# Residual on TensorE, gates by a negated maximum, high weight halves by a casting DMA, key and value expansion on GpSimd

## The edit

- **Residual.** Before, VectorE made x1 = x + gate * attention from the bank. After, ScalarE scales `wo` and the bias `bo` by the gate once, TensorE adds x to the bank by a product with the f32 identity, and ScalarE copies the bank to x1.
- **Gates.** For the logits of the first two batches the gate bias is added by TensorE; VectorE takes the maximum of the bank, negated, and ScalarE makes the exponential with it as its bias, one instruction for each of four tiles. For the first batch it accumulates the sums too. Before, VectorE added the bias, took the maximum, subtracted it and, for the sums, reduced.
- **High weight halves.** ScalarE's 17 copies to f16 are gone. GpSimd issues three DMAs that load the same weights from memory a second time and cast them; its first low half waits for all three.
- **Expansion.** GpSimd makes the expanded high keys of batches 2 and 3 and the expanded values of batches 1 to 3. Before, VectorE did.
- **Order.** On VectorE the shift of the scores no longer waits behind the residual in steps without moments.

```diff
                     th, tl = cols(xt_hi, b * TPB + t), cols(xt_lo, b * TPB + t)
-                    nc.tensor.matmul(out, th, gw_hi[:, :], start=True, stop=False)
+                    if soon(n):
+                        nc.tensor.matmul(out, bo_pick[:, :], bo_rows[:, DIM:DIM + EXPERTS], start=True, stop=False)
+                    nc.tensor.matmul(out, th, gw_hi[:, :], start=not soon(n), stop=False)
...
-                    pe.wait_ge(vbd_step, t.batch + 3)
+                    pe.wait_ge(vbd_step, 3)
+                    if t.batch >= 1:
+                        pe.wait_ge(vbd_rest, 1)
...
-                nc.tensor.matmul(bank[6][:, 0:DIM], bo_pick[:, :], bo_rows[:, :], start=True, stop=False)
+                nc.tensor.matmul(bank[6][:, 0:DIM], bo_pick[:, :], bo_rows[:, 0:DIM], start=True, stop=False)
+                nc.tensor.matmul(bank[6][:, 0:DIM], ident, cols(x, t.n), start=False, stop=False)
...
+                if not t.after(1):
+                    pe.wait_ge(wo_gated, 1)
...
-                    pe.wait_ge(logit_step, (CW_NORM - BATCHES) * 2 + 1)
+                    pe.wait_ge(exp_ready, CW_NORM - BATCHES + 1)
...
-            nc.scalar.activation(bo_rows[:, :], rows[0:2 * KEYS, ROW_BO:ROW_BO + DIM], ACT.Copy).then_inc(bo_hi_ready, 1)
+            act.wait_ge(gates_ready, 1)
+            bo_own = rows[0:2 * KEYS, ROW_BO:ROW_BO + DIM]
+            nc.scalar.activation(bo_own, bo_own, ACT.Copy, scale=gates[0:2 * KEYS, 0:1]).then_inc(bo_gated, 1)
+            nc.scalar.activation(a("wo"), a("wo"), ACT.Copy, scale=gates[:, 0:1]).then_inc(wo_gated, 1)
+            act.wait_ge(bo_gated, 1)
+            nc.scalar.activation(bo_rows[:, :], rows[0:2 * KEYS, ROW_BO:ROW_BO + DIM + EXPERTS], ACT.Copy).then_inc(bo_hi_ready, 1)
...
-            def weights_hi(c, r):
-                j = unit_split_at(c, r)
-                if j is None:
-                    return
-                if isinstance(j, int) and j == 0:
-                    act.wait_ge(first_w_loaded, 48)
-                if isinstance(j, int) and j == FIRST_UNITS:
-                    act.wait_ge(w_loaded, 48)
-                nc.scalar.activation(unit_weights(w_hi, j), unit_weights(w_raw, j), ACT.Copy).then_inc(w_hi_ready, 1)
...
-                nc.scalar.activation(cols(expd, b, TE), logit_of(n), ACT.Exp).then_inc(exp_ready, 1)
+                if late_norm(n):
+                    nc.scalar.activation(cols(expd, b, TE), logit_of(n), ACT.Exp).then_inc(exp_ready, 1)
+                    return
+                for t in range(TPB):
+                    ins = nc.scalar.activation(cols(expd, b * TPB + t, EXPERTS), cols(product_bank(n), t, EXPERTS), ACT.Exp,
+                                               bias=cols(lmax, t, 1), accum_out=cols(lsum, t, 1) if b == 0 else None)
+                ins.then_inc(exp_ready, 1)
...
+            def residual_copy(t):
+                if not t.exists:
+                    return
+                act.wait_ge(attn_psum, t.n + 1)
+                nc.scalar.activation(cols(x1, t.n), bank[6][:, 0:DIM], ACT.Copy).then_inc(x1_ready, 1)
...
                 prob_t_copy(Tile(c, r, -1))
+                residual_copy(Tile(c, r, -3))
                 if (c, r) == CW_AT:
                     first_cw_t_copy()
...
-            KEYS_AT = {(FIRST_C, 3): 1, (0, 3): 2, (1, 3): 3}
+            KEYS_AT = {(FIRST_C, 3): 1}
...
-            def residual(t):
-
-                if not t.exists:
-                    return
-                dve.wait_ge(attn_psum, t.n + 1)
-                nc.vector.scalar_tensor_tensor(cols(x1, t.n), bank[6][:, 0:DIM], gates[:, 0:1], cols(x, t.n),
-                                               ALU.mult, ALU.add).then_inc(x1_ready, 1)
...
+            def logits_negated_maximum(n):
+                b = n - BATCHES
+                dve.wait_ge(logit_psum, b + 1)
+                if b >= 1:
+                    dve.wait_ge(exp_ready, b)
+                nc.vector.tensor_reduce(lmax[:, :], product_bank(n)[:, 0:TE].rearrange("p (t e) -> p t e", t=TPB), AXX,
+                                        ALU.max, negate=True).then_inc(logit_ready, 1)
...
-                nc.vector.tensor_reduce(lsum[:, 0:nt], ex, AXX, ALU.add).then_inc(lsum_ready, 1)
-                dve.wait_ge(lsum_ready, item + 1)
+                if item >= 1:
+                    nc.vector.tensor_reduce(lsum[:, 0:nt], ex, AXX, ALU.add).then_inc(lsum_ready, 1)
+                    dve.wait_ge(lsum_ready, item)
...
                 score_maximum(Tile(c, r, 0))
-                residual(Tile(c, r, -3))
+                if moments_of is None:
+                    shift_scores(Tile(c, r, 0))
                 residual_wait(Tile(c, r, -3))
                 if moments_of is None:
-                    shift_scores(Tile(c, r, 0))
                     run_routes(ROUTE, c, r, (2,))
...
-                    logits_biased(n)
-                    logits_maximum(n)
-                    logits_shifted(n)
+                    logits_negated_maximum(n)
...
-                if (c, r) == VALUES_AT:
-                    values_apart(1, BATCHES - 1)
...
-                pool.wait_ge(w_hi_ready, j + 1)
+                if j == 0:
+                    pool.wait_ge(first_w_loaded, 48)
+                    pool.wait_ge(w_hi_loaded, 48)
+                if j == FIRST_UNITS:
+                    pool.wait_ge(w_loaded, 48)
...
+            CAST_AT, VALUES_AT = (FIRST_C, 3), (0, 2)
+
+            def load_w_hi():
+                for k, w_d in enumerate((w1_d, w3_d, w2_d)):
+                    pool.dma_start(w_hi[:, k * FW:(k + 1) * FW], w_d).then_inc(w_hi_loaded, 16)
+
+            def keys_hi_apart(b):
+                pool.wait_ge(kbd_hi_ready, b)
+                nc.gpsimd.tensor_tensor(
+                    heads(cols(kbd_hi, b, HK)), over_heads(cols(k_hi, b, KEYS)), per_head(a("head_of_row"), KEYS), ALU.mult)\
+                    .then_inc(kbd_hi_ready, 1)
+
+            def values_apart():
+                n = (BATCHES - 1) * CHUNKS
+                v = span(v_rep, DIM, (BATCHES - 1) * DIM).rearrange("p (n h d) -> p n h d", n=n, h=HPC)
+                own = a("head_of_key").unsqueeze(1).unsqueeze(3).to_broadcast([P, n, HPC, HD])
+                v_heads = v_bd[:, :, :].rearrange("p n (h d) -> p n h d", h=HPC)
+                pool.wait_ge(vbd_step, 3)
+                nc.gpsimd.tensor_tensor(v_heads[:, CHUNKS:CHUNKS + n, :, 0:HD], v, own, ALU.mult).then_inc(vbd_rest, 1)
...
                     keys_lo_apart(KEYS_AT[c, r])
+                    if KEYS_AT[c, r] >= 2:
+                        keys_hi_apart(KEYS_AT[c, r])
+                if (c, r) == CAST_AT:
+                    load_w_hi()
+                if (c, r) == VALUES_AT:
+                    values_apart()
```

More of the change, by code:

```diff
@@ L111, in program @@
         ident16 = sb("ident16", [P, P], F16)
-        bo_rows, bo_pick = sb("bo_rows", [2 * KEYS, DIM], F16), sb("bo_pick", [2 * KEYS, P], F16)
+        bo_rows, bo_pick = sb("bo_rows", [2 * KEYS, DIM + EXPERTS], F16), sb("bo_pick", [2 * KEYS, P], F16)
         bound = sb("bound", [P, TILES * KEYS], F32)
@@ L179, in program @@
             sem("k_psum"), sem("v_psum"), sem("k_step"), sem("kbd_hi_ready"), sem("kbd_lo_ready"))
+        vbd_rest = sem("vbd_rest")
         vbd_step, open_ready, bound_ready, presets = sem("vbd_step"), sem("open_ready"), sem("bound_ready"), sem("presets")
@@ L182, in program @@
             sem("masked_ready"), sem("ident16_ready"), sem("side_hi_ready"), sem("side_lo_ready"))
+        wo_gated, bo_gated = sem("wo_gated"), sem("bo_gated")
         pick_cleared, bo_pick_ready, bo_hi_ready, bo_ready = (
             sem("pick_cleared"), sem("bo_pick_ready"), sem("bo_hi_ready"), sem("bo_ready"))
-        w_hi_ready, w_split = sem("w_hi_ready"), sem("w_split")
+        w_hi_loaded, w_split = sem("w_hi_loaded"), sem("w_split")
         eps_ready, neg_mean_ready = sem("eps_ready"), sem("neg_mean_ready")
@@ L312, in late_norm, with soon @@
             return isinstance(n, int) and n >= LAST_NORM - 1
+        def soon(n):
+            return not late_norm(n)
         HALVED = [0, 2 * BATCHES - 2, 2 * BATCHES - 1]
@@ L509, in norm_transpose @@
                 if isinstance(n, int) and n == LAST_NORM:
-                    pe.wait_ge(logit_step, (n - BATCHES - 1) * 2 + 1)
+                    pe.wait_ge(logit_step, 1)
                 for t in range(TPB):
@@ L911, in step @@
                 transpose_of, shift_of = norm_at(c, r, TRANSPOSE), norm_at(c, r, SHIFT)
-                if transpose_of is None:
-                    weights_hi(c, r)
-                elif not runs_out:
+                if transpose_of is not None and not runs_out:
                     copy_hi(transpose_of)
@@ L974, in h_hi_halves @@
                         .then_inc(h_hi_ready, 1)
-            WEIGHTS_HI_AT = {(0, 2): 1, (0, 4): 2, (1, 2): 3}
             def y_copy(b):
@@ L996, in chunk @@
                             copy_hi(LAST_NORM - 1)
```

(15 more changed lines are left out.)

## What the kernel has to compute

```python
x = x + tanh(g_xattn[0]) * xattn(layernorm(x), ctx, ctx, mask, fside)   # softmax(q k / sqrt(8), masked, + fside) v, then @ Wo.T + bo
x = x + tanh(g_ffn[0]) * ffn(layernorm(x))

def ffn(x):
    scores = softmax(x @ gw + gb)                # 32 experts in 8 groups of 4
    # group score: sum of its top 2; keep 4 groups, then the top 4 experts of them
    cw = zeros(T, 32); cw[t, indices] = scores[t, indices]
    y = sum over e of cw[:, e:e+1] * ((silu(x @ w1[e] + b1[e]) * (x @ w3[e] + b3[e])) @ w2[e] + b2[e])
    return y + (silu(x @ sw1 + sb1) * (x @ sw3 + sb3)) @ sw2 + sb2
```

## Where the time went without the edit

| what | us |
|---|---|
| median of 3 runs | 235.77 (234.34 to 236.3) |
| the profiled execution | 236.32, span 234.5 |
| TensorE busy | 211.9 (90%) |
| VectorE busy | 187.0 (80%) |
| GpSimd busy | 157.7 (67%) |
| ScalarE busy | 150.7 (64%) |

### Its profile

The page is one execution under the profiler, slowest core; times in us unless marked ns, Lnnn a source line. Parts: engine busy times, 40 slices in busy tenths (PEclk is TensorE's granted clock), DMA queues, the critical chain, the costliest instruction groups (busy, mean ns, idle before and its releaser), DMA issues.

```text
span 234.5 us, 4169 instructions
## 1 busy us (share of the span) xinstructions
PE 211.9 (90%) x1120; PEld 113.0 (48%) x1120; DVE 187.0 (80%) x487; ACT 150.7 (64%) x283; POOL 157.7 (67%) x211
## 2 busy tenths in 40 slices
PE   6758879999599789799999899999999999999983
PEld 2524556667377564344544354444454444444431
DVE  4567979997999987799985889976889876768771
ACT  3347466787365768567779676676666766676661
POOL 1678995998578336889654877666685666555561
PEclk9999979999979999999999999999999999999999
DMA  5895000000000067557045585254585354477301
GB/s 174 292 421 240 1 3 0 3 3 0 0 4 0 13 177 160 112 103 167 1 136 121 114 182 137 45 131 124 119 179 151 86 155 111 99 176 163 107 0 45
DMA packets 12360, 24.92 MB, mean 106 GB/s; under 512 B 1234, under 2 KB 2228, under 8 KB 12340
## 3 DMA queue, kind: packets, MB, share of 16 engines
q1 hardware_dynamic: 12340, 24.69, 40.6%
HBM read 23.38 MB, written 1.31 MB: 105 GB/s over the span
## 4 chain that ended last, share of the span: by engine, by line
PE 46%; POOL 11%; issue 5%; DVE 3%; ACT 2%; POOLq 0%; DVEq 0%; ACTq 0%
PE bank L481 15%; PE bank L482 14%; PE bank L483 14%; POOL side_lo L1599 7%; POOL w_lo L1490 2%; PE bank L589 1%; PE bank L718 1%; ACT L946 1%; ACT prob_t L849 1%; DVE smax L1187 0%; POOL rstd L1455 0%; PE bank L617 0%; ACT xn L794 0%; DVE score L1196 0%; DVE bank L1181 0%
## 5 line engine op out<-in xcount | busy, mean ns | idle before, releaser
L1599 POOL TENSOR_TENSOR side_lo<-prob_t,side_hi 128x512 f16<-128x512 f32 x67 | 77.6, 1159 | 42.1 <-ACT side_hi L965 41.1
L1334 DVE SCALAR_TENSOR_TENSOR bank<-bank,fb,score 128x512 f32<-128x512 f32 x63 | 47.6, 755 | 13.8 <-PE bank L483 12.9
L965 ACT ACTIVATE side_hi<-prob_t 128x512 f16<-128x512 f32 x67 | 42.0, 627 | 25.0 <-DVE prob_t L1343 24.7
L957 ACT ACTIVATE score<-bank,fb 128x512 f32<-128x512 f32 x68 | 46.3, 681 | 14.8 <-PE bank L483 13.7
L481 PE MATMUL bank<-xt_hi,w_hi 128*128 128x512 f16 x136 | 51.5, 379 | 0.0
L482 PE MATMUL bank<-xt_lo,w_hi 128*128 128x512 f16 x136 | 51.5, 379 | 0.0
L483 PE MATMUL bank<-xt_hi,w_lo 128*128 128x512 f16 x136 | 51.5, 379 | 0.0
L1343 DVE TENSOR_TENSOR prob_t<-bank,cw_all 128x512 f32<-128x512 f32 x63 | 43.6, 692 | 6.5
L481 PE MATMUL bank<-side_hi,w_hi 128*128 128x512 f16 (+1 forms) x69 | 26.0, 377 | 4.1 <-POOL side_lo L1599 3.9
L483 PE MATMUL bank<-side_hi,w_lo 128*128 128x512 f16 (+1 forms) x69 | 25.9, 376 | 0.0
L482 PE MATMUL bank<-side_lo,w_hi 128*128 128x512 f16 (+1 forms) x69 | 25.9, 376 | 0.0
(11 more groups left out here) (156 smaller groups left out, 347.3 us busy)
## 6 DMA issues: line engine op xcount, KB each, us to landing
cw_all<-cw_scratch SPq DMA_DIRECT2D x24, 512.0 KB, 6.2
cw_all<-cw_scratch SPq DMA_DIRECT2D x8, 384.0 KB, 5.4
w_raw<-w_in SPq DMA_DIRECT2D x3, 960.0 KB, 10.0
x<-x_in SPq DMA_DIRECT2D x4, 256.0 KB, 8.0
cw_all<-cw_scratch SPq DMA_DIRECT2D x8, 128.0 KB, 3.0
fside<-fside_in SPq DMA_DIRECT2D x1, 768.0 KB, 9.0
y_out<-x SPq DMA_DIRECT2D x3, 256.0 KB, 6.9
att<-att_in SPq DMA_DIRECT2D x1, 512.0 KB, 5.0
```

The costliest lines, as they stand in the source:

```text
L957: nc.scalar.activation(silu[:, par, :], bank[2 * par][:, :], ACT.Silu, bias=cols(fb, FB_B1 + j, 1)).then_inc(silu_ready, 1)
L965: nc.scalar.activation(h_hi[:, (b + r) % HBUFS, :], h_v[:, (b + r) % 2, :], ACT.Copy).then_inc(h_hi_ready, 1)
L1334: nc.vector.scalar_tensor_tensor(h_u[:, :], h_u[:, :], cols(fb, FB_B3 + j, 1), silu[:, par, :], ALU.add, ALU.mult).then_inc(u_ready, 1)
L1599: nc.gpsimd.tensor_tensor(h_lo[:, at, :], h_v[:, (b + r) % 2, :], h_hi[:, at, :], ALU.subtract)\
```

## Expected

VectorE and TensorE together were taken to bound the attention stage, GpSimd nearly as full, and TensorE the feed-forward stage. 235.8 - 3.0 (attention stage) - 1.7 (GpSimd's wait) = 231.1 us; predicted 231.0 us, range 226.5 to 236.5 us.

## On the chip

Change in run time: +1.2%.

The changed kernel takes 238.81 us (median of 4 runs, 237.61 to 239.34) against 235.9 us before (median of 4 runs, 234.34 to 236.3). The ratio is 1.0119, with a 95% interval of 1.0071 to 1.0166: slower by 1.2%, where 231.0 us was forecast. Medians here are of all runs of a kernel; the ratios and their intervals leave out the few executions that fell in a slower state.

The account below looks back on a forecast made before the run.

Parts of the forecast that it names:

- the high halves by DMA save GpSimd's wait and with it 1.7 us: Before the low halves at 90.08 us, GpSimd's 6.13 us wait for ScalarE would take in their subtractions: 1.7 us less.
- the attention stage gets 3 us shorter through a lighter VectorE: VectorE loses about 10 us, so most of TensorE's 3.9 us idle and 1.7 us low-clock cost goes: 3 us shorter.
- TensorE's residual products cost 3.5 us: In the attention stage a second f32 product per tile adds about 0.22 us on TensorE; 16 tiles cost 3.5 us.
- the strongest way to a slower kernel: GpSimd, 238.5 us: Added GpSimd work delays bounds and query halves by 5 to 6 us net: 238.5 us; slower by over 1%, chance 0.14.

## Afterwards

### Why the prediction of 231.0 us was wrong

**The main cause: the casting transfers.** GpSimd issues three transfers that load the high halves of the weights, and the issue holds GpSimd for 1.87 us. The change as a whole took 238.81 us, at a ratio of 1.0119 to the kernel before. With the high weight halves copied by ScalarE again and all else of the change kept, it took 233.98 us, at 0.9922. The transfers thus cost 2.0% (1.0119 - 0.9922), some 4.6 us, and turn a gain of 0.8% into a loss of 1.2%. With the expansion of keys and values back on VectorE the same comparison gives 1.2%: 237.44 us (1.0071) with the transfers, 235.3 us (0.9948) without. So the transfers cost 1.2 to 2.0% in a kernel that keeps the change's added work on TensorE.

**How they cost it, as the traces show.** GpSimd issues them ahead of the inverse deviation of a layer norm. In the kernel without them the inverse deviation starts 1.35 us earlier (27.04 instead of 28.39 us; the score bound ahead of it took GpSimd 0.47 us longer there), ScalarE normalises earlier, and the exponential behind it in ScalarE's fixed order comes 1.37 us earlier. With the transfers TensorE stands idle for 1.93 us instead of 0.52 us and then runs at the lower of its two clocks for about 3.5 us. The kernel before had an idle time of 1.39 us and the lower clock at this place too: the rest of the change removes both, and the transfers bring them back. The stretch from tile 3 to tile 5 of the 16 takes 11.38 us with the transfers and 9.31 us without, and the feed-forward stage starts 2.65 us later. About 1 us of these 2.65 us arose before tile 3, where VectorE's expansion of keys, begun at 25.07 us and so before the issue at 26.21 us, took 1.75 us instead of 0.66 us; that is not the issue's doing. In the pair that gives 1.2% it is the kernel without the transfers that has the long expansion (1.77 us against 0.68 us), so the cost of 1.2% is not explained by it.

TensorE's granted clock over all runs points to the clock as a large part of the cost: 0.973 on average in the changed kernel (4 runs: 0.974, 0.962, 0.975, 0.982) and 0.989 without the transfers (10 runs), which over 235 us is 3.7 us of TensorE's time at full clock (0.016 x 235). The landing of the transfers is not what is waited for: GpSimd stood idle for only 0.24 us ahead of the first low half that needs them. Their traffic (a DMA share of 1.03 to 1.07 from 30 to 36 us) was not tried apart from their issue, nor was the issue at another place, so that the issue and not the traffic is at work rests on the timeline; GpSimd's operations beside the traffic were no longer than without it (1.25 and 1.04 us against 1.25 and 1.05 us).

The Trainium skill ("DMA: Bandwidth & Descriptors", section "SWDGE vs HWDGE vs iDMA") says that for transfers issued from GpSimd a program on one of GpSimd's own cores computes the descriptors, the records that tell the DMA engines what to move. By that rule the issue is work of GpSimd, and the trace agrees in that each of the three issues held GpSimd, for 0.55 to 0.79 us; what GpSimd did in that time no run here shows.

**Forecast: the high halves by DMA save GpSimd's wait and with it 1.7 us.** This is the step that failed, in its sign. The wait of 6.13 us for ScalarE's high halves did vanish, but the first low half of hidden values came at 91.78 us where it had come at 91.83 us, because GpSimd now waited 6.98 us for ScalarE's hidden values. That forecast looked at where the transfers' result was used, and gave their issue no price in its sum, though what stood behind the issue set the pace: the term counted as 1.7 us less, and the transfers made the kernel 1.2 to 2.0% slower.

**Forecast: the attention stage gets 3 us shorter through a lighter VectorE, and TensorE's residual products cost 3.5 us.** The mechanism was right for the middle of the stage, and the sizes were off. VectorE lost 9 us, TensorE's waits between tiles 5 and 14 went, and so did a stretch at the lower clock (0.83 from 60 to 70 us before, 1.00 after): 34.88 us instead of 37.81 us, 2.9 us less. But each residual product holds 0.32 us and not 0.22 us (16 of them, 5.1 us). The gate bias product was left out of the sum: a set of logits takes 1.09 us where it took 0.31 us, twice, 1.6 us in all. Together TensorE got 6.7 us and not 3.5 us, and the stretch from tile 14 to the feed-forward stage took 3.4 us more (18.37 instead of 14.98 us, of which a stretch at the lower clock is about 1.7 us). Even without the transfers the feed-forward stage started only 1.1 us earlier than before (91.13 instead of 92.23 us), and not 3 us. Still, this work doesn't make the kernel slower than before: with GpSimd's parts taken back and all of TensorE's added work kept it took 235.3 us, at 0.9948.

**Forecast as the strongest way to a slower kernel: GpSimd, 238.5 us.** It was given a chance of 0.14. The engine was right and the place was not, and that 238.5 us lies so near the measured 238.81 us is in part luck. It named bounds and query halves between 40 and 60 us; what was late was the inverse deviation at 28 us. The expansions, which it counted too, cost nothing that shows: without the transfers the kernel runs at 0.9922 with them on GpSimd, and at 0.9948 with them on VectorE. With the transfers left in, putting the expansions back on VectorE gave 1.0071 against 1.0119, with overlapping intervals.

**The parts do not add up.** Alone on the kernel before, the residual's part takes 235.36 us (1.0), the gates' part 235.53 us (0.9978) and GpSimd's parts 235.93 us (1.0014); together they take 238.81 us (1.0119). Alone, GpSimd's parts also relieve VectorE, by 2.7 us of busy time, while it sets the pace: tiles 3 to 5 took 1.6 us longer than before, tiles 5 to 14 took 2.3 us less. With the residual and the gates moved, VectorE has room and, as the traces suggest, only the cost is left. The transfers are also not the only part whose removal makes the changed kernel as fast as the one before: leaving out the gate bias product, with the transfers kept, gave 235.12 us (0.9973), a fall of 1.5% (3.4 us) for 1.6 us of work. The clock is a candidate for the rest: it averaged 0.985 over these ten runs against 0.973, and the profile shows one stretch at the lower clock where the changed kernel shows three. Why was not settled, since kernels with this product and others without it showed such stretches.

### What to carry to other kernels

Moving work to a transfer that GpSimd issues is not free on GpSimd: look at what stands behind the issue in its order, and consider a place where nothing urgent follows (no run here tried another place). A relief is worth something only on the engine that sets the pace, so parts that move work from the same engine must be costed together, in the kernel that the other parts leave. When a change of several parts disappoints, take parts back one at a time from the whole; here no part tried alone on the kernel before showed the culprit.

### What the runs showed of the hardware that was not expected

- Three casting transfers of 544 KB each kept GpSimd busy for 1.87 us, and landed a median of 8.2 us after their issue.
- TensorE's clock fell to half (0.50) for about 3.5 us in two kinds of place. In the changed kernel it did so about 1 us after work had resumed from an idle time of 1.93 us, and again from about 76.7 us with no idle time before it: TensorE had been busy without a gap from 74 us on. In the kernel with the gates' part alone an idle time of 1.40 us was followed by full clock, in the kernel before one of 1.39 us by half. One trace does not say when it will fall.
- Four bias products of 64 rows and 32 columns among twelve of 128 rows made the set take 1.09 us instead of 0.31 us. In the timeline each bias product behind a narrow one starts 0.10 to 0.11 us after it, and the next one 0.10 to 0.13 us after the bias product, where the other narrow products follow each other in 0.02 to 0.05 us.
- The expansion of keys, 128x512 f16, took a median of 1.69 us on VectorE before and 1.05 us on GpSimd after, but the shortest on VectorE took 0.68 us. The instructions on that tile, first in the kernel before, then in the changed one (shortest, median and longest in ns, then the first and last start):

```profile
L1083 DVE TENSOR_TENSOR kbd_hi<-k_hi,att x4: 684/1688/1768, 9.2 to 59.0; 128x512 f16<-128x512 f16 x4
```

```profile
L1592 POOL TENSOR_TENSOR kbd_hi<-k_hi,att x2: 1042/1050/1058, 34.3 to 52.6; 128x512 f16<-128x512 f16 x2
```

Where VectorE's expansion and GpSimd's score bound ran side by side from 25 us on, one of the two took long: VectorE's in the changed kernel, GpSimd's in the kernel without the casting transfers. Which of them it is, these rows do not explain.

```profile
25.00 1.26 POOL L1561 TENSOR_TENSOR cw_all<-bound,fside 128x512 f32<-128x512 f32 x1
25.07 1.75 DVE L1098 TENSOR_TENSOR kbd_hi<-k_hi,att 128x512 f16<-128x512 f16 x1
```

```profile
24.98 0.66 DVE L1115 TENSOR_TENSOR kbd_hi<-k_hi,att 128x512 f16<-128x512 f16 x1
25.04 1.73 POOL L1574 TENSOR_TENSOR cw_all<-bound,fside 128x512 f32<-128x512 f32 x1
```

- ScalarE's exponential with a sum needs a second instruction: in the changed kernel's groups of ScalarE, each of the four sums reads its accumulator for 0.21 us, beside 0.29 us for the exponential.

```profile
L893 ACT ACTIVATE expd<-bank,lmax 128x32 f32<-128x32 f32 x8 | 1.9, 292 | 0.0
L893 ACT ACTIVATION_READ_ACCUMULATOR expd<-bank,lmax 128x1 f32 x4 | 0.8, 212 | 0.0
```
